# Scan state by heads in 64-row products, state update in 64-column products, decayed C without zero blocks

## The chip, the cores and the metric

One core of a Trainium2 chip runs the kernel. The metric is device time in microseconds of the whole launch. In the profile, PE is TensorE's products, PEld its weight loads, DVE is VectorE, ACT ScalarE, POOL GpSimd and SP SyncE.

## The reference, cut to what matters

The input u is 16 sequences of 1024 tokens of width 256. Each token row is normalised, and three terms are added: the row itself, a Mamba-2 layer and a feed-forward layer with weights and activations rounded to FP4. The change touches the scan of the Mamba-2 layer alone: 4 heads of 128 columns, a state of 64 rows per head, one B and one C (64 wide) shared by the heads.

```python
cum = jnp.cumsum(dtc * A, axis=2)
att = scores[..., None] * decay * dtc[:, :, None, :, :]           # scores = C B^T, decay = exp(cum_i - cum_j), i >= j
y_intra = jnp.einsum('bcijh,bcjhp->bcihp', att, xc)
states = jnp.einsum('bcln,bclh,bclhp->bchpn', Bc, dtc * decay_to_end, xc)
# over the chunks: carry = carry * chunk_decay + states
y_inter = jnp.einsum('bcln,bclh,bchpn->bclhp', Cc, jnp.exp(cum), prev_states)
```

The kernel's chunk is 128 tokens, which gives the same result as the reference's 64. After the scan, y + D x is gated with silu(z), normalised over 512 columns and multiplied by the output projection.

## The kernel before

A sequence is two blocks (h = 0 and 1) of 512 tokens, a block is 4 tiles (t = 0 to 3) of 128 tokens. `blocks` (L491) writes out the order of work of both blocks by hand in a loop over 15 sequences and once more for the last; each engine has its own `body(at, h, more)`. While the scan and the feed-forward product of block `at` run, the front half of the next block is made (`nxt`: normalisation, FP4 rounding, projections, the convolution's taps, the running sums). The first part of the next block's feed-forward (`ffn_up(nxt, 0)`), its first `scan_in` and its `log_decays` come at the end of a body.

Engines are tied by semaphores. `Signal.at(place, n)` gives a semaphore with the count that it has once the n-th piece of that block is done. The eight PSUM banks are dealt in turn to a list of jobs (L253 to L324): a job's bank is its place in the list modulo 8, and `read_by` (L472 to L489) tells which signal frees it for the next job of that bank. `bank.filled` is counted up by TensorE, `bank.emptied` waits for the signal of the job before.

What one tile's scan takes:

- `scan_in` (L668, TensorE): x of the four heads turned into token rows (bank `xtok`, L674), B and C turned (L679), and the scores as a product of 64 rows (L680) of C, which SyncE has moved to partitions 0 to 63 of `c2` (`move_c`, L534, two DMAs of 128 KB a block).
- `scan_operands` (L1438, VectorE): `xdt` = x dt, `bw` = B times the decay to the end of the tile, 4 heads of 64 columns.
- `attend` (L1120, GpSimd): `att` = scores times decay for the 4 heads (L1126), then `ce` (L1130), C times exp(cum). C lies in `c2` twice, in partitions 0 to 63 of its first half and 64 to 127 of its second, and the rest is zero. So a pair of heads, whose states lie in partitions 0 to 63 and 64 to 127 of `state`, is one product of 128 rows with 256 columns, half of them meeting zeros.
- `scan_out` (L683, TensorE): into bank `y`, for each pair the carried-state product (L694, 256 columns) and the two heads' own products (L697, 128 columns); then into bank `state` the update (L705), for each pair 128 x 256 columns, of which the two diagonal 64 x 128 parts are used.
- `with_skip` (L1453) and `carry_on` (L1464), VectorE: y plus D x in one operation of 128x512 (L1461); state = kept + new in two operations of 64 partitions (L1472 for the first tile of a sequence, L1474 else).
- `keep` (L1134, GpSimd): `kept` = state times the tile's decay (L1138). `gated` (L1107): g times silu(z) (L1111).

All these products are fp32. TensorE makes each of them in two steps, a weight load and a product each, so the trace has two records for a call in the code.

In TensorE's body `scan_out` comes after the z projections (tile 0), straight after `scan_in` of the next tile (tiles 1 and 2) and after `h_turn` (tile 3). The transposition of the next block's u (L591) follows `scan_out` of tile 1, and needs `u2n`, which ScalarE makes (L815) from VectorE's `norm_apply` (L1227). VectorE gets there by `h_to_grid` (L1432, L1435), the loop's turn if h = 0, `h_make` (L1418 to L1428), `norm_stats` (up to L1215) and `norm_second` (L1219 to L1223), which goes to GpSimd and back for a root (`root`, L1054, queued after `attend` of tile 1). `output` (L721) takes the feed-forward's down projection (L727), the sum of squares (L732) and the output projection (L736). `less_sum` (L1391) empties the bank that `output` of tile 2 needs. At the end of a block VectorE's taps (L1406) go to three silus on ScalarE (L882), which come after the gates of `ffn_up(nxt, 0)` (L846) in ScalarE's order and ahead of `decays` (L905), on which `bw` of the next block's tile 0 (L1450) waits.

## Time and profile before

| | |
|---|---|
| time before, median of 3 | 2562.53 us (2561.56 to 2563.51) |
| the profiled execution's own time | 2562.72 us |
| its span | 2561.0 us |
| granted TensorE clock over the span | 0.996 |
| PE busy | 2374.6 us (93%), 13186 records |
| PEld busy | 2019.9 us (79%) |
| DVE busy | 2099.8 us (82%) |
| ACT busy | 1419.0 us (55%) |
| POOL busy | 1436.7 us (56%) |

The set-up takes the first 100 us or so, the rest are 32 blocks. Busy time counts the records' lengths. Products overlap at their ends, so for TensorE the distance between the starts of records says more than their lengths. A row of the timeline merges like instructions that follow one another: its count is at the end, its time is from the first start to the last end, and what stands in brackets is the engine's idle time before it with what ended it.

### The profile page before, as it was taken

How to read it: one execution, taken by the hardware profiler on the slowest of the kernel's cores; microseconds unless marked ns; L12 is line 12 of the kernel's file. 1: busy time of each engine (PE TensorE's matmuls, PEld its weight loads, DVE VectorE, ACT ScalarE, POOL GpSimd, SP SyncE). 2: the span in 40 equal slices, each digit the busy share in tenths (PEclk: the TensorE clock that was granted, in tenths of full speed). 3: DMA queues.
4: the chain of work that ended last, by engine and by line, in shares of the span. 5: the costliest groups of instructions: out<-in, count | busy, mean ns of one | idle time of the engine just before them, and what ended most of it. 6: DMA issues, size and time to landing. Idle time of an engine off the chain costs nothing.

```text
span 2561.0 us, 42756 instructions
## 1 busy us (share of the span) xinstructions
PE 2374.6 (93%) x13186; PEld 2019.9 (79%) x13186; DVE 2099.8 (82%) x3782; ACT 1419.0 (55%) x2996; POOL 1436.7 (56%) x1285
## 2 busy tenths in 40 slices
PE   0599999999999999999999999999999999999998
PEld 0488788788878888888788878888888788878887
DVE  7788787887888898788897888898788888888884
ACT  0455556555656546656556555646556655556653
POOL 1056555565555566565566555556565566555555
PEclk9899999999999999999999999999999999999999
DMA  2000000000000000000000000000000000000000
GB/s 77 13 5 17 23 22 23 5 21 19 21 23 21 6 22 17 23 22 23 5 22 19 21 23 22 14 13 17 23 22 23 13 13 21 19 23 22 21 5 17
DMA packets 44438, 49.92 MB, mean 19 GB/s; under 512 B 3820, under 2 KB 39408, under 8 KB 44144
## 3 DMA queue, kind: packets, MB, share of 16 engines
q1 hardware_dynamic: 42104, 45.82, 5.9%
q8 instruction: 140, 2.29, 0.4%
q14 instruction: 154, 1.26, 0.2%
q10 hardware_dynamic: 2040, 0.54, 0.1%
HBM read 21.19 MB, written 16.78 MB: 15 GB/s over the span
## 4 chain that ended last, share of the span: by engine, by line
PE 60%; DVE 17%; issue 10%; ACT 7%; POOL 1%; DVEq 1%; ACTq 0%; POOLq 0%
PE bank L604 13%; PE bank L727 10%; PE bank L619 10%; PE bank L736 7%; DVE xcs L1406 6%; PE bank L694 3%; PE bank L697 2%; PE bank L705 2%; PE bank L591 2%; PE bank L717 2%; ACT L905 2%; DVE xv L1227 1%; ACT xqt_hi L839 1%; PE bank L643 1%; ACT arena L905 1%
## 5 line engine op out<-in xcount | busy, mean ns | idle before, releaser
L1406 DVE SCALAR_TENSOR_TENSOR xcs<-xraw,cw,xcs 128x512 f32<-128x512 f32 x480 | 415.9, 920 | 4.1 <-ACT xcs L875 3.1
L727 PE MATMUL bank<-wdown_t,ht 128*128 128x256 f32 (+1 forms) x1536 | 379.8, 389 | 14.2 <-DVE less_sum L1391 12.5
L619 PE MATMUL bank<-wgu_hi,xqt_hi 128*128 128x352 f32 x1024 | 347.8, 340 | 6.5 <-ACT arena L909 3.8
L727 PEld LDWEIGHTS bank<-wdown_t,ht 128*128 128x128 f32 (+1 forms) x1536 | 273.5, 189 | 96.7 <-issue 67.4
L619 PE MATMUL bank<-wgu_hi,xqt_lo 128*128 128x352 f32 x1024 | 331.1, 323 | 0.0
L619 PE MATMUL bank<-wgu_lo,xqt_hi 128*128 128x352 f32 x1024 | 331.0, 323 | 0.0
L846 ACT ACTIVATE sg<-bank 128x352 f32<-128x352 f32 x256 | 113.4, 464 | 299.7 <-PE bank L619 298.8
L1111 POOL TENSOR_TENSOR g<-g,arena 128x512 f32<-128x512 f32 x128 | 184.4, 1441 | 147.6 <-DVE g L1461 147.6
L1095 POOL TENSOR_TENSOR hv<-hv,hrs 128x704 f32<-128x704 f32 x128 | 177.7, 1388 | 136.8 <-DVE hrs L1428 136.8
L736 PE MATMUL bank<-wout_t,g 128*128 128x256 f32 x1024 | 252.6, 389 | 0.0
L1116 POOL TENSOR_TENSOR gsq<-gsq 128x256 f32<-128x256 f32 x128 | 105.3, 823 | 261.4 <-ACT gsq L925 261.3
L604 PE MATMUL bank<-u2t_hi,win_hi 128*128 128x512 f32 x576 | 239.8, 416 | 0.0
L1100 POOL TENSOR_TENSOR hv<-hv,hs 128x704 f32<-128x704 f32 x128 | 178.8, 1397 | 106.1 <-DVE hv L1435 106.1
L920 ACT ACTIVATE he<-hv 128x704 bf16<-128x704 f32 x128 | 101.9, 796 | 231.2 <-POOL hv L1095 231.0
L604 PE MATMUL bank<-u2t_lo,win_hi 128*128 128x512 f32 x576 | 228.5, 397 | 0.0
L604 PE MATMUL bank<-u2t_hi,win_lo 128*128 128x512 f32 x576 | 225.9, 392 | 0.0
L1104 POOL TENSOR_TENSOR rg<-rq,minus_half 128x1 f32<-128x1 f32 x128 | 98.3, 768 | 226.6 <-DVE rq L1480 226.6
L619 PEld LDWEIGHTS bank<-wgu_hi,xqt_hi 128*128 128x128 f32 x1024 | 193.9, 189 | 10.7 <-ACT arena L905 4.0
L736 PEld LDWEIGHTS bank<-wout_t,g 128*128 128x128 f32 x1024 | 184.8, 190 | 19.8
L619 PEld LDWEIGHTS bank<-wgu_lo,xqt_hi 128*128 128x128 f32 x1024 | 194.1, 190 | 1.4
L619 PEld LDWEIGHTS bank<-wgu_hi,xqt_lo 128*128 128x128 f32 x1024 | 193.6, 189 | 0.0
L1130 POOL TENSOR_TENSOR ce<-arena 128x512 f32<-128x512 f32 x128 | 185.4, 1449 | 0.0
(194 smaller groups left out, 5968.9 us busy)
## 6 DMA issues: line engine op xcount, KB each, us to landing
u_in<-in_L_attn_u SPq DMA_DIRECT2D x32, 512.0 KB, 3.5
out<-u_in SPq DMA_DIRECT2D x32, 512.0 KB, 2.9
arena<-xcs SPq DMA_DIRECT2D x64, 128.0 KB, 2.4
arena<-in_L_attn_in_proj_w SPq DMA_DIRECT2D x1, 1152.0 KB
hv<-in_L_ffn_w_down SPq DMA_DIRECT2D x1, 704.0 KB
arena<-in_L_ffn_w_gate SPq DMA_DIRECT2D x1, 640.0 KB
arena<-in_L_ffn_w_up SPq DMA_DIRECT2D x1, 640.0 KB
g<-in_L_attn_out_proj_w SPq DMA_DIRECT2D x1, 512.0 KB
```

The source lines that it names most:

```text
L604: mm = nc.tensor.matmul(banks[b][:, :], wt[:, k, col:col + P], x[:, k, :], start=(n == 0), stop=(n == 3 * KT - 1))
L619: mm = nc.tensor.matmul(banks[b][:, 0:FH], x[:, k, t * P:(t + 1) * P], wt[:, k, c0:c0 + FH], start=(n == 0), stop=(n == 3 * KT - 1))
L727: nc.tensor.matmul(banks[b][:, DIM:2 * DIM], ht[0:w, t % 2, k, :], wdown_t[0:w, k, :], start=(k == 0), stop=(k == FT - 1))
L736: mm = nc.tensor.matmul(banks[b][:, 0:DIM], g[:, t % 2, m], wout_t[:, m, :], start=(m == 0), stop=(m == ZT - 1))
L846: act.activation(sg[:, j * FH:(j + 1) * FH], banks[b][:, 0:FH], ACT.Silu).then_inc(sg_done.sem, 1)
L920: act.activation(he[:, :], hv[:, t % 2], ACT.Abs, scale=LIFT).then_inc(hc_done.sem, 1)
L1095: pool.tensor_tensor(v, v, spread(hrs[:, t % 2], HB), ALU.mult).then_inc(hv_done.sem, 1)
L1100: pool.tensor_tensor(v, v, spread(hs[:, t % 2], HB), ALU.mult).then_inc(hq_done.sem, 1)
L1111: pool.tensor_tensor(g[:, t % 2], g[:, t % 2], zs[:, :, t * P:(t + 1) * P], ALU.mult).then_inc(g_done.sem, 1)
L1116: pool.tensor_tensor(gsq[:, t % 2, 0:2], gsq[:, t % 2, 0:2], gsq[:, t % 2, 2:4], ALU.add).then_inc(gpair_done.sem, 1)
L1130: pool.tensor_tensor(ce[:, t % 2], carry[:, t].unsqueeze(2).broadcast_to((P, PAIRS, 2, P)), c2[:, :, t * P:(t + 1) * P].unsqueeze(1).broad ...
L1406: dve.scalar_tensor_tensor(out=xc[h][:, m, :], in0=xraw[:, m, j:j + BLOCK], scalar=cw[:, m, j:j + 1], in1=xc[h][:, m, :], op0=ALU.mult, op ...
```

## The change

The state's layout stays as it is: an even head of a pair in partitions 0 to 63, the odd one in 64 to 127. `c2` now holds C in both halves of the partitions and has no zeros, and `ce` is 256 columns wide instead of 512. The carried-state product is made per head, 64 rows by 128 columns, from the head's half of the partitions. The even heads' y goes to one bank (`y, t, 0`), the odd heads' y to another (`y, t, 1`), 256 columns each. The update of the state is a product of 64 columns (bw of one head) per head, written to partitions 0 to 63 or 64 to 127 of the other 256 columns of the even bank; it comes first in `scan_out`, ahead of the carried-state products and of the heads' own. `with_skip` becomes two operations of 128x256, one for each bank, and `carry_on` one of 128x256 over all partitions. The even bank is freed by `state_done` and the odd one by `yd_done`. TensorE waits for `bw` first and for `att` last. GpSimd's memset of the zeros becomes a mere count on a semaphore.

```diff
--- before.py
+++ after.py
@@ -219,12 +219,12 @@
         xcs = sb("xcs", [P, 2, XT, BLOCK])
         xc = [xcs[:, 0], xcs[:, 1]]
         xd = sb("xd", [P, ZT, BLOCK])
-        c2 = arena[:, part + part // 2:2 * part].rearrange("p (o i) -> p o i", o=2)
+        c2 = arena[:, part + part // 2:part + part // 2 + BLOCK]
         xdt = sb("xdt", [P, 2, HEADS, P])
         scm = sb("scm", [P, 2, P])
         att = sb("att", [P, 2, HEADS, P])
         bw = sb("bw", [P, 2, HEADS, STATE])
-        ce = sb("ce", [P, 2, PAIRS, 2, P])
+        ce = sb("ce", [P, 2, PAIRS, P])
         state = sb("state", [P, 2, PAIRS, P])
         kept = sb("kept", [P, PAIRS, P])
         g = sb("g", [P, 2, HEADS, P])
@@ -267,8 +267,8 @@
             job("score", t, of_next=(t == 0))
 
         def scan_out_jobs(t):
-            job("y", t)
-            job("state", t)
+            job("y", t, 0)
+            job("y", t, 1)
 
         def output_jobs(t):
             job("sumsq", t)
@@ -383,7 +383,7 @@
         raw_ready = sem("raw_ready")
         a_exp = sem("a_exp")
         sums_set = sem("sums_set")
-        c2_zero = sem("c2_zero")
+        weights_moved = sem("weights_moved")
         waited = sem("waited")
         moved = [sem("moved_by_dve"), sem("moved_by_act")]
         weight_hi = sem("weight_hi")
@@ -485,8 +485,11 @@
                 bank.read_by["up", t, j] = (h_done, 2 * t + j)
                 bank.read_by["ht", t, j] = (ht_done, 2 * t + j)
             for name, by in (("seg", decay_done), ("cum", carry_done), ("xtok", xdt_done), ("score", bw_done),
-                             ("sumsq", rq_done), ("out", out_done), ("y", yd_done), ("state", state_done)):
+                             ("sumsq", rq_done), ("out", out_done)):
                 bank.read_by[name, t] = (by, t)
+
+            bank.read_by["y", t, 0] = (state_done, t)
+            bank.read_by["y", t, 1] = (yd_done, t)
 
         def blocks(eng, body):
 
@@ -538,10 +541,10 @@
                 sp.wait_ge(*ce_done.at(at.plus(-1)))
                 sp.sem_inc(waited, 1)
                 sp.wait_ge(*scm_done.at(at.plus(-1)))
-                sp.dma_start(c2[0:STATE, 0, :], xc[h][STATE:P, XT - 1, :]).then_inc(c_moved.sem, 16)
-                sp.dma_start(c2[STATE:P, 1, :], xc[h][STATE:P, XT - 1, :]).then_inc(c_moved.sem, 16)
-
-            sp.wait_ge(c2_zero, 1)
+                sp.dma_start(c2[0:STATE, :], xc[h][STATE:P, XT - 1, :]).then_inc(c_moved.sem, 16)
+                sp.dma_start(c2[STATE:P, :], xc[h][STATE:P, XT - 1, :]).then_inc(c_moved.sem, 16)
+
+            sp.wait_ge(weights_moved, 1)
             move_c(start, 0)
 
             def body(at, h, more):
@@ -677,35 +680,34 @@
                 pe.wait_ge(*c_moved.at(at))
                 pe.wait_ge(*bank.emptied(at, "score", t))
                 nc.tensor.transpose(banks[b][:, 0:P], xc[h][:, XT - 1, cols], ident[:, :])
-                nc.tensor.matmul(banks[b][:, P:2 * P], xc[h][0:STATE, XT - 1, cols], c2[0:STATE, 0, cols],
+                nc.tensor.matmul(banks[b][:, P:2 * P], xc[h][0:STATE, XT - 1, cols], c2[0:STATE, cols],
                                  start=True, stop=True).then_inc(bank.filled_sem[b], 1)
 
             def scan_out(at, h, t):
                 first = h == 0 and t == 0
-                b = bank.of("y", t)
+                even, odd = bank.of("y", t, 0), bank.of("y", t, 1)
                 pe.wait_ge(*xdt_done.at(at, t))
-                pe.wait_ge(*att_done.at(at, t))
-                pe.wait_ge(*bank.emptied(at, "y", t))
+                pe.wait_ge(*bw_done.at(at, t))
+                pe.wait_ge(*bank.emptied(at, "y", t, 0))
+                for m in range(HEADS):
+                    c0 = (PAIRS + m // 2) * P
+                    nc.tensor.matmul(banks[even][m % 2 * STATE:(m % 2 + 1) * STATE, c0:c0 + P],
+                                     bw[:, t % 2, m], xdt[:, t % 2, m], start=True, stop=True)
+                pe.wait_ge(*bank.emptied(at, "y", t, 1))
                 if not first:
                     pe.wait_ge(*ce_done.at(at, t))
                     pe.wait_ge(*state_done.at(*before_tile(at, t)))
-                for c in range(PAIRS):
-                    if not first:
-                        nc.tensor.matmul(banks[b][:, 2 * c * P:2 * (c + 1) * P], state[:, t % 2, c],
-                                         ce[:, t % 2, c].rearrange("p o i -> p (o i)"), start=True, stop=False)
-                    for m in range(2 * c, 2 * c + 2):
-                        mm = nc.tensor.matmul(banks[b][:, m * P:(m + 1) * P], xdt[:, t % 2, m], att[:, t % 2, m],
-                                              start=first, stop=first or m % 2 == 1)
-                mm.then_inc(bank.filled_sem[b], 1)
-                b = bank.of("state", t)
-                pe.wait_ge(*bw_done.at(at, t))
-                pe.wait_ge(*bank.emptied(at, "state", t))
-                for c in range(PAIRS):
-                    two = slice(2 * c, 2 * c + 2)
-                    mm = nc.tensor.matmul(banks[b][:, 2 * c * P:2 * (c + 1) * P],
-                                          bw[:, t % 2, two].rearrange("p o n -> p (o n)"),
-                                          xdt[:, t % 2, two].rearrange("p o i -> p (o i)"), start=True, stop=True)
-                mm.then_inc(bank.filled_sem[b], 1)
+                    for m in range(HEADS):
+                        rows = slice(m % 2 * STATE, (m % 2 + 1) * STATE)
+                        nc.tensor.matmul(banks[odd if m % 2 else even][:, m // 2 * P:(m // 2 + 1) * P],
+                                         state[rows, t % 2, m // 2], ce[rows, t % 2, m // 2], start=(m < 2), stop=False)
+                pe.wait_ge(*att_done.at(at, t))
+                for m in (0, 2, 1, 3):
+                    b = odd if m % 2 else even
+                    mm = nc.tensor.matmul(banks[b][:, m // 2 * P:(m // 2 + 1) * P], xdt[:, t % 2, m], att[:, t % 2, m],
+                                          start=first and m < 2, stop=(m >= 2))
+                    if m >= 2:
+                        mm.then_inc(bank.filled_sem[b], 1)
 
             def h_turn(at, t):
                 pe.wait_ge(*hq_done.at(at, t))
@@ -1087,7 +1089,7 @@
 
             pool.wait_ge(moved[0], reads[0])
             pool.wait_ge(moved[1], reads[1])
-            pool.memset(c2[:, :, :], 0.0).then_inc(c2_zero, 1)
+            pool.sem_inc(weights_moved, 1)
 
             def h_over_scale(at, t):
                 pool.wait_ge(*hscale_done.at(at, t))
@@ -1122,13 +1124,13 @@
                 pool.wait_ge(*scm_done.at(at, t))
                 pool.wait_ge(*decay_done.at(at, t))
                 place, last = two_before(at, t)
-                pool.wait_ge(*bank.filled(place, "state", last))
+                pool.wait_ge(*bank.filled(place, "y", last, 1))
                 pool.tensor_tensor(att[:, t % 2], decay[:, t], scm[:, t % 2].unsqueeze(1).broadcast_to((P, HEADS, P)),
                                    ALU.mult).then_inc(att_done.sem, 1)
                 pool.wait_ge(*carry_done.at(at, t))
                 pool.wait_ge(*c_moved.at(at))
-                pool.tensor_tensor(ce[:, t % 2], carry[:, t].unsqueeze(2).broadcast_to((P, PAIRS, 2, P)),
-                                   c2[:, :, t * P:(t + 1) * P].unsqueeze(1).broadcast_to((P, PAIRS, 2, P)),
+                pool.tensor_tensor(ce[:, t % 2], carry[:, t],
+                                   c2[:, t * P:(t + 1) * P].unsqueeze(1).broadcast_to((P, PAIRS, P)),
                                    ALU.mult).then_inc(ce_done.sem, 1)
 
             def keep(at, h, t):
@@ -1440,7 +1442,7 @@
                 b = bank.of("xtok", t)
                 dve.wait_ge(*bank.filled(at, "xtok", t))
                 place, last = two_before(at, t)
-                dve.wait_ge(*bank.filled(place, "state", last))
+                dve.wait_ge(*bank.filled(place, "y", last, 1))
                 dve.tensor_tensor(xdt[:, t % 2], banks[b][:, :].rearrange("p (h i) -> p h i", h=HEADS),
                                   dts[:, h, t].unsqueeze(2).broadcast_to((P, HEADS, P)), ALU.mult).then_inc(xdt_done.sem, 1)
                 b2 = bank.of("score", t)
@@ -1452,26 +1454,28 @@
 
             def with_skip(at, t):
 
-                b = bank.of("y", t)
-                dve.wait_ge(*bank.filled(at, "y", t))
+                even, odd = bank.of("y", t, 0), bank.of("y", t, 1)
+                dve.wait_ge(*bank.filled(at, "y", t, 0))
+                dve.wait_ge(*bank.filled(at, "y", t, 1))
                 dve.wait_ge(*xd_done.at(at))
                 place, last = two_before(at, t)
                 dve.wait_ge(*bank.filled(place, "out", last))
                 dve.wait_ge(*gsq_done.at(place, last))
-                dve.tensor_tensor(g[:, t % 2], banks[b][:, :].rearrange("p (h i) -> p h i", h=HEADS),
-                                  xd[:, :, t * P:(t + 1) * P], ALU.add).then_inc(yd_done.sem, 1)
+                for o, b in ((0, even), (1, odd)):
+                    ins = dve.tensor_tensor(g[:, t % 2, o::2], banks[b][:, 0:PAIRS * P].rearrange("p (c i) -> p c i", c=PAIRS),
+                                            xd[:, o::2, t * P:(t + 1) * P], ALU.add)
+                ins.then_inc(yd_done.sem, 1)
 
             def carry_on(at, h, t):
 
-                b = bank.of("state", t)
-                dve.wait_ge(*bank.filled(at, "state", t))
-                psum = banks[b][:, :].rearrange("p (c o i) -> p c o i", c=PAIRS, o=2)
+                b = bank.of("y", t, 0)
+                dve.wait_ge(*bank.filled(at, "y", t, 0))
+                psum = banks[b][:, PAIRS * P:2 * PAIRS * P].rearrange("p (c i) -> p c i", c=PAIRS)
                 dve.wait_ge(*kept_done.at(at, t))
-                for odd, rows in ((0, slice(0, STATE)), (1, slice(STATE, P))):
-                    if h == 0 and t == 0:
-                        ins = dve.tensor_copy(state[rows, (t + 1) % 2], psum[rows, :, odd])
-                    else:
-                        ins = dve.tensor_tensor(state[rows, (t + 1) % 2], psum[rows, :, odd], kept[rows], ALU.add)
+                if h == 0 and t == 0:
+                    ins = dve.tensor_copy(state[:, (t + 1) % 2], psum)
+                else:
+                    ins = dve.tensor_tensor(state[:, (t + 1) % 2], psum, kept[:, :, :], ALU.add)
                 ins.then_inc(state_done.sem, 1)
 
             def rms(at, t):
```

## Rows read from the trace of the kernel before

**Rows 1.** The page, part 4: the chain that ended last, by engine.

```profile
PE 60%; DVE 17%; issue 10%; ACT 7%; POOL 1%; DVEq 1%; ACTq 0%; POOLq 0%
```

**Rows 2.** The timeline of VectorE, 1273 to 1426 us: start, us, engine, operation, [idle before].

```profile
1273.05 0.42 DVE L1450 TENSOR_TENSOR bw<-bank,arena 128x256 f32<-128x256 f32 x1 [1.36 <-ACT arena L905]
...
1348.52 0.42 DVE L1450 TENSOR_TENSOR bw<-bank,arena 128x256 f32<-128x256 f32 x1 [1.36 <-ACT arena L905]
...
1425.97 0.42 DVE L1450 TENSOR_TENSOR bw<-bank,arena 128x256 f32<-128x256 f32 x1 [1.37 <-ACT arena L905]
```

**Rows 3.** TensorE's waits over 1273.5 to 1426 us: us in total, times, longest.

```profile
PE bank L591 <- ACT u2n L815: 1.4, 1, 1.4
...
PE bank L727 <- DVE less_sum L1391: 0.8, 1, 0.8
```

**Rows 4.** The timeline of ScalarE, 1341 to 1345 us.

```profile
1341.92 0.47 ACT L846 ACTIVATE sg<-bank 128x352 f32<-128x352 f32 x1 [1.45 <-PE bank L619]
1342.48 1.95 ACT L882 ACTIVATE xcs<-xcs 128x512 f32<-128x512 f32 x3
```

**Rows 5.** The timeline of VectorE, 1337 to 1345 us.

```profile
1341.70 2.07 DVE L1406 SCALAR_TENSOR_TENSOR xcs<-xraw,cw,xcs 128x512 f32<-128x512 f32 x3
```

**Rows 6.** The timeline of TensorE's products, 1239.2 to 1242.8 us.

```profile
1239.36 0.27 PE L679 MATMUL bank<-ident,xcs 128*128 128x128 f32 x1
1239.57 0.48 PE L680 MATMUL bank<-arena,xcs 64*128 64x128 f32 x2
1239.98 0.70 PE L694 MATMUL bank<-ce,state 128*128 128x256 f32 x2
1240.52 0.61 PE L697 MATMUL bank<-att,xdt 128*128 128x128 f32 x4
...
1241.84 1.03 PE L705 MATMUL bank<-xdt,bw 128*128 128x256 f32 x4
```

**Rows 7.** The timeline of TensorE's weight loads, 1239.2 to 1253 us.

```profile
1239.57 0.29 PEld L680 LDWEIGHTS bank<-arena,xcs 64*128 64x128 f32 x2 [0.17 <-issue]
1239.98 0.30 PEld L694 LDWEIGHTS bank<-ce,state 128*128 128x128 f32 x2
...
1251.89 0.80 PEld L643 LDWEIGHTS bank<-upto,da 128*36 128x36 f32 x8 [0.36 <-issue]
1252.89 0.30 PEld L647 LDWEIGHTS bank<-da,upto 128*128 128x128 f32 x2 [0.20 <-issue]
```

**Rows 8.** Weight loads grouped by line and shape: busy us, mean ns, idle before.

```profile
L643 PEld LDWEIGHTS bank<-upto,da 128*36 128x36 f32 x256 | 25.6, 112 | 11.6 <-issue 11.6
```

**Rows 9.** The timeline of GpSimd, 1201 to 1216 us.

```profile
1201.72 1.30 POOL L1130 TENSOR_TENSOR ce<-arena 128x512 f32<-128x512 f32 x1
...
1212.83 1.27 POOL L1130 TENSOR_TENSOR ce<-arena 128x512 f32<-128x512 f32 x1
1214.21 1.01 POOL L1054 TENSOR_TENSOR rstd<-ve,minus_half 128x4 f32<-128x4 f32 x1
```

**Rows 10.** The instructions of line L1138: ns least/median/most, first and last start, shape.

```profile
L1138 POOL TENSOR_TENSOR kept<-state,arena x112: 612/667/1280, 148.8 to 2540.3; 128x256 f32<-128x256 f32 x112
```

**Rows 11.** The timeline of VectorE, 1201 to 1220 us.

```profile
1202.40 1.37 DVE L1432 SCALAR_TENSOR_TENSOR hv<-he,hv 128x704 f32<-128x704 bf16 x1
...
1207.40 0.95 DVE L1418 TENSOR_TENSOR hv<-sg,bank 128x352 f32<-128x352 f32 x2 [2.70 <-issue]
...
1213.07 1.06 DVE L1215 TENSOR_SCALAR ve<-mv 128x4 f32<-128x4 f32 x1
1215.26 0.17 DVE L1219 TENSOR_TENSOR ve<-mv,rstd 128x4 f32<-128x4 f32 x1 [1.13 <-POOL rstd L1054]
...
1215.74 0.88 DVE L1432 SCALAR_TENSOR_TENSOR hv<-he,hv 128x704 f32<-128x704 bf16 x1
```

**Rows 12.** VectorE's operations grouped by line and shape: busy us, mean ns, idle before.

```profile
L1474 DVE TENSOR_TENSOR state<-bank,kept 64x256 f32<-64x256 f32 x224 | 93.3, 417 | 1.9 <-PE bank L705 0.3
...
L1461 DVE TENSOR_TENSOR g<-bank,xd 128x512 f32<-128x512 f32 x128 | 87.1, 681 | 2.8 <-PE bank L697 2.8
```

## The prediction

> **What bounds the kernel now.** I read the page first, then the time of one sequence in the VectorE timeline, then TensorE's waits, then the timelines of the stretches around the change. The chain that ended last is 60% TensorE, 17% VectorE, 10% issue [rows 1]: no one engine bounds it, and the question is which of the 128 scan steps lie on TensorE's part. The write of bw for a block's tile 0 (L1450) marks the same place in every block [rows 2]: the stretch that ends with the second row (body with h = 1) takes 75.47 us, the one that ends with the third (body with h = 0, which follows the loop's turn) 77.45 us. A sequence is both, 152.9 us, and there are 16. In one sequence TensorE waits 1.4 us at L591, for u2n, and 0.8 us at L727, for less_sum, once each, both with h = 0 [rows 3]. With h = 1 it runs from L664 to the end of the feed-forward products of the next block without a wait of either kind, so all four scan steps of that body count there. With h = 0 the steps of tiles 0 and 1 have 1.40 us of cover, and those of tiles 2 and 3 have 0.82 us. At the end of TensorE's stretch ScalarE gets its gate products at 1341.9 and starts three silus at 1342.48, while VectorE's last three taps run from 1341.70 to 1343.77 [rows 4, 5]. The third silu could start 1.3 us after the first, and starts at about 1343.8 with the last tap; so TensorE has 0.19 us of slack there and no more.
>
> **TensorE's products.** In the timeline of a tile [rows 6] L694's first pair of records has its first weights by 1240.09 (a load of 0.11 us, below) and L697 begins at 1240.52: 0.43 us for two records of 256 columns, 0.215 each. The carried-state products have four of them, 0.86 us, and so has the state update (L705), 0.86. The heads' own products (L697) are records of 128 columns: four in 0.61 us, which counts the last one to its end, 0.27 long; so 0.11 each, and 0.88 us for eight. The change leaves L697 as it is. State update and carried-state products become eight records each of 128 columns: 8 x 109 = 0.87 us if one follows the other, as now, and 4 x 109 = 0.44 us if those of the two halves run entirely beside one another. No row shows a record in the other half, so these are my bounds for each.
> Which is nearer? A weight load starts when the product before it starts, and a 128-column load that nothing hides takes 0.11 us: the second load of L680 or L694 follows 0.11 us after the first (0.29 or 0.30 for two of 0.19) [rows 7]. A head's second product in its half is followed at once by the other half's load. In the state update this load has 64 columns; a 36-column load reads 112 ns [rows 8] where a 128-column one reads 0.19 us, 0.85 ns a column, so 64 columns take 54 ns less than 108, 54 ns. The other half's product can then begin 54 ns after its forerunner. Taken for the state update: 4 x (109 + 54) = 0.65 us, 0.22 less than before. In the carried-state products the load has 128 columns, 108 ns, as long as the product: taken 0.87 us, no gain.
>
> **Change of shape.** L679 starts at 1239.36; the two 64-row products of L680 follow, and the weights of L694 are loaded at 1239.98 and take 0.11 more: 0.73 us for three records that need 0.33 [rows 6, 7]. That is 0.20 us for each of two changes of shape, 0.09 before the load and the exposed load of 0.11. The eight 36-column products of L643 take 1.00 us from their first load to the load of L647 [rows 7]: 0.87 of products, 0.03 of load, and 0.09 again. So a change into the 64-column form costs 0.09 + 0.054 = 0.144, out of it or out of the 64-row form 0.20. Before, tiles 1 and 2 have two changes (into and out of L680); now they have four, in which out of L680 turns into 64 columns: + 0.34. Tile 3, and tile 0 with h = 1, have no L680 just ahead: + 0.144 + 0.20 + 0.20 = + 0.54. Tile 0 with h = 0 has no carried-state product: + 0.34.
> With the 0.22 gained, TensorE's step is + 0.12 for tiles 1 and 2, + 0.32 for tile 3 and for tile 0 with h = 1, + 0.12 for tile 0 with h = 0. With h = 1 a block is + 0.88; with h = 0 it is + 0.24 before L591 and + 0.44 after it.
> The rows show the wait for the array to empty at each change of shape. The Trainium skill, TensorEngine Tiling (Array Packing), Key Properties, says the same of a change of mode, and there the trace agrees at 0.09 us. The same section says that different tiles load weights and multiply in parallel; by that the two kinds of product would take 0.44 us each, which is the second case below.
>
> **GpSimd and VectorE.** The product ce shrinks from 128x512, 1.27 to 1.30 us [rows 9], to 128x256. The nearest row is kept (L1138) of that size, 612 ns at least and 667 in the median [rows 10], so I take 0.65 us, a gain of 0.64. It matters where VectorE stands behind it. With h = 0, ce runs from 1201.72 to 1203.02, and L1432, begun at 1202.40, takes 1.37 us instead of some 0.88 (its length at 1215.74) [rows 11]: 0.47 goes. Then ce of tile 1 runs from 1212.83 to 1214.10; L1215, four columns wide, takes 1.06 us to 1214.13, and the root L1054 queued behind ce starts at 1214.21, for which L1219 waits 1.13 us [rows 9, 11]. With the shorter ce both are 0.63 sooner (all but 0.01 of what it gains). Between the two, L1418 waits 2.7 us for issue after the loop's turn [rows 11], which moves with it. All that follows up to u2n is in order on VectorE, so u2n is ready 1.10 us sooner with h = 0. TensorE can use 1.40 - 0.24 = 1.16, so all of it. With h = 1 TensorE is the later one and it brings nothing.
> Bounds: 0 if ce costs as much as now or VectorE's delay has another cause, 1.40 by TensorE's cover.
> The carry-on is two 64x256 operations of 417 ns, and becomes one; with skip is one 128x512 of 681 ns and becomes two of 128x256 [rows 12]. All three new ones have 256 columns, so I take 417 ns for each: 1.25 us instead of 1.52. That is - 0.26 a tile, and - 0.52 for tiles 2 and 3, which lie in the stretch where VectorE runs without a gap. In it less_sum comes after tile 2 alone, so it is 0.26 sooner. Bounds for a tile: 0 (two halves as dear as the one operation that is saved besides) and 0.42 (one operation less).
> Moved waits: TensorE now waits for bw ahead of att, which is later on GpSimd anyway; the transpose of tile 2 now waits for the carry-on (at most 0.4 us later, with h = 0, within the cover of 1.40). The two 128 KB DMAs on SyncE are the same. The memset that goes is set-up work beside the weights' handling, once: nothing.
>
> **The sum for a sequence.** h = 0: L591 moves by - 1.10. From there TensorE reaches L727 at - 1.10 + 0.44 - 0.82 = - 1.48, less_sum is there at - 1.10 - 0.26 = - 1.36, the later of the two. With the slack of 0.19 the silus end 1.55 sooner, and VectorE's taps, at - 1.10 - 0.52 = - 1.62, are ahead of that. h = 1: + 0.88 - 0.19 = + 0.69. Together - 0.86 us, in 15 sequences - 13 us (the first has no turn before it). Against the profiled execution's 2562.7 us (span 2561.0) that is 2550; the median before, 2562.5, is the same within 0.2.
>
> **The rivals.**
> Halves wholly side by side: both kinds of product 0.44. Then tiles 1 and 2 are - 0.50, tile 3 and tile 0 with h = 1 - 0.30. h = 1: TensorE - 1.79, VectorE - 0.80 - 0.52 = - 1.32, which decides; h = 0: less_sum decides, - 1.55. That is - 2.9 a sequence, - 43 us, 2520. With the state update alone at 0.44 it is - 0.11 and - 1.55, - 25 us, 2538. For it: nothing in the two halves shares rows and bank. Against it: each load follows the product ahead of it in every row.
> Halves in turn: both 0.87. Then h = 1 is + 1.76 - 0.19 = + 1.57. With h = 0, + 0.68 leaves 0.72 before L591, and after it - 0.72 + 0.88 - 0.82 - 0.19 = - 0.85. Together + 0.72, + 11 us, 2574: slower. It decides from the point where TensorE's step grows by more than about 0.33 us a tile. For it: all records now follow in turn.
> Every change of half empties the array as a change of shape does: three times 0.144 and three times 0.20 a tile on top, + 1.03. h = 1 is + 5.7, h = 0 + 2.7, + 125 us, 2688. Against it: the shape stays the same from head to head.
> No relief from GpSimd: u2n is not sooner. h = 0 is then - 0.26 - 0.19 = - 0.45 by less_sum, h = 1 + 0.69, + 4 us, 2566: no change.
>
> **How the numbers follow.** Forecast 0.40, side by side 0.20, halves in turn 0.19, emptied at every half 0.08, no relief 0.13. Some 0.2% (5 us) can be told from no change here. Faster is the forecast but for 0.02 of it, and side by side: 0.58. Same is that 0.02 and no relief: 0.15. Slower is 0.19 + 0.08 = 0.27. The range takes in the halves in turn at its top and side by side at its bottom, each with a few us for the bounds: 2516 to 2578, leaving out the emptied array.
>
> **What would show it.** The step after the change in TensorE's timeline: starts of the records of the 64-column products (109 ns within a head, 54 from head to head), of the 64-row products (109 throughout), loads 0.09 us late at three places. ce near 0.65 us; L1215 and L1432 shorter with h = 0; L591's wait near 0.06 us or gone; L727's wait gone; the blocks 76.2 (h = 1) and 75.9 us (h = 0). The prediction is wrong if the half changes cost something the rows don't show, if L591's wait stays at 1.4, or if the wait for the silus goes back to VectorE.

## The result and the profile after

The changed kernel takes 2530.05 us in the median of four runs (2527.83 to 2531.92), the kernel before beside it 2562.9 (2561.56 to 2563.51): a ratio of 0.9875, 95% interval 0.9863 to 0.9887. That is 32 us less, where 13 were forecast. The span of the profiled execution is 2528.8 us. Lines of the changed kernel are 2 to 4 higher than before: `h_to_grid` is L1434 and L1437, `ce` L1132, `bw` L1452, less_sum L1393.

The page, part 4, answers to [rows 1]:

```profile
PE 65%; DVE 15%; issue 8%; ACT 6%; POOL 1%; DVEq 1%; ACTq 0%; POOLq 0%
```

The timeline of VectorE, the same three marks as [rows 2]:

```profile
1257.47 0.42 DVE L1452 TENSOR_TENSOR bw<-bank,arena 128x256 f32<-128x256 f32 x1 [1.37 <-ACT arena L907]
...
1332.08 0.42 DVE L1452 TENSOR_TENSOR bw<-bank,arena 128x256 f32<-128x256 f32 x1 [1.37 <-ACT arena L907]
...
1408.49 0.42 DVE L1452 TENSOR_TENSOR bw<-bank,arena 128x256 f32<-128x256 f32 x1 [1.37 <-ACT arena L907]
```

The block with h = 1 takes 74.61 us (75.47 before), the one with h = 0 76.41 (77.45). Both are shorter, by 0.86 and 1.04. The mark of the second block lies at 199.9 us (202.4 before), that of the last at 2463.7 (2494.3): 28 of the 32 us fall between them, the rest in the set-up with the first block and behind the last mark.

TensorE's waits over that sequence (1257.6 to 1408.4 us) answer to [rows 3]:

```profile
PE bank L729 <- DVE less_sum L1393: 1.9, 2, 1.0
PE bank L594 <- ACT u2n L817: 1.3, 1, 1.3
```

The wait for u2n is still there (1.3 us here, 1.3 to 1.9 from sequence to sequence), and the one for less_sum has grown from 0.8 us once to 0.9 and 1.0 us, once in each block. TensorE now waits more for VectorE's results, in a kernel that is faster. Its products in the timeline, tile 2, answer to [rows 6]:

```profile
1226.01 0.27 PE L682 MATMUL bank<-ident,xcs 128*128 128x128 f32 x1
1226.21 0.48 PE L683 MATMUL bank<-arena,xcs 64*128 64x128 f32 x2
1226.63 0.66 PE L694 MATMUL bank<-xdt,bw 128*64 128x128 f32 x8
1227.21 0.72 PE L702 MATMUL bank<-ce,state 64*128 64x128 f32 x8
1227.86 1.16 PE L707 MATMUL bank<-att,xdt 128*128 128x128 f32 x8
1228.85 2.95 PE L729 MATMUL bank<-wdown_t,ht 128*128 128x256 f32 x12
```

From L694 to L702 it is 0.58 us, which holds a change of shape (0.144 by the prediction) and so 0.44 for eight records of the state update; from L702 to L707 0.65, less 0.20, 0.45 for the carried state. That is four slots of 0.11 us for eight records: the two halves run side by side. Record by record, the two halves' products start 7 ns apart (1226.896 and 1226.903), and the next pair 0.109 us after them; the first products of L702 start 0.20 us after the last ones of L694, and the second ones 0.21 after the first, as the prediction's price for a change of shape has it. The step from L682 to L729 is 2.84 us; before it was 3.35 (from 1239.36, [rows 6], to the first L727 at 1242.71). TensorE's step fell by 0.51 us.

GpSimd and VectorE around the start of a sequence, first GpSimd's timeline, which answers to [rows 9], then VectorE's, which answers to [rows 11]:

```profile
1187.10 0.74 POOL L1132 TENSOR_TENSOR ce<-arena 128x256 f32<-128x256 f32 x1
...
1198.29 0.73 POOL L1132 TENSOR_TENSOR ce<-arena 128x256 f32<-128x256 f32 x1
1199.12 1.02 POOL L1056 TENSOR_TENSOR rstd<-ve,minus_half 128x4 f32<-128x4 f32 x1
```

```profile
1187.79 0.88 DVE L1434 SCALAR_TENSOR_TENSOR hv<-he,hv 128x704 f32<-128x704 bf16 x1
...
1192.85 0.95 DVE L1420 TENSOR_TENSOR hv<-sg,bank 128x352 f32<-128x352 f32 x2 [3.25 <-issue]
...
1198.52 0.52 DVE L1217 TENSOR_SCALAR ve<-mv 128x4 f32<-128x4 f32 x1
```

L1434 is 0.49 us shorter, as forecast, but the loop's turn behind it takes 3.25 instead of 2.70 us, and L1420 starts where it did, 11.8 us after the mark. L1217 fell from 1.06 to 0.52.

The place that the prediction did not look at is tile 3. The timeline of both engines, first of the kernel before, then of the changed one:

```profile
1246.80 1.13 DVE L1432 SCALAR_TENSOR_TENSOR hv<-he,hv 128x704 f32<-128x704 bf16 x1
1247.13 1.95 POOL L1130 TENSOR_TENSOR ce<-arena 128x512 f32<-128x512 f32 x1
...
1247.96 1.87 DVE L1435 SCALAR_TENSOR_TENSOR hv<-he,hv 128x704 f32<-128x704 bf16 x1
...
1249.05 1.95 POOL L1111 TENSOR_TENSOR g<-g,arena 128x512 f32<-128x512 f32 x1
```

```profile
1232.06 1.12 DVE L1434 SCALAR_TENSOR_TENSOR hv<-he,hv 128x704 f32<-128x704 bf16 x1 [0.40 <-ACT he L922]
1232.39 1.37 POOL L1132 TENSOR_TENSOR ce<-arena 128x256 f32<-128x256 f32 x1
1233.21 1.30 DVE L1437 SCALAR_TENSOR_TENSOR hv<-he,hv 128x704 f32<-128x704 bf16 x1
...
1233.73 1.93 POOL L1113 TENSOR_TENSOR g<-g,arena 128x512 f32<-128x512 f32 x1
```

The two engines take turns. L1432 is running, so ce waits for it and reads 1.95 us instead of 1.3; L1435 then waits for ce and reads 1.87 instead of 0.88. After the change ce reads 1.37, its own 0.73 and its wait, and L1437 1.30: 0.57 us less, and about as much (0.55) in the block with h = 1.

### The profile page after: what moved, and what is told of

Its sections match the earlier page's. It is cut to its first block, busy times and chain, and to the rows that moved or that the text cites. A ratio compares the mean times of both kernels' runs of the same rounds, so it can differ in the third digit from the quotient of the medians.

```text
span 2528.8 us, 44623 instructions
## 1 busy us (share of the span) xinstructions
PE 2329.2 (92%) x14146; PEld 1959.4 (77%) x14146; DVE 2041.4 (81%) x3782; ACT 1419.3 (56%) x2996; POOL 1352.8 (53%) x1284
## 4 chain that ended last, share of the span: by engine, by line
PE 65%; DVE 15%; issue 8%; ACT 6%; POOL 1%; DVEq 1%; ACTq 0%; POOLq 0%
PE bank L607 13%; PE bank L622 11%; PE bank L729 11%; PE bank L738 7%; DVE xcs L1408 5%; PE bank L707 4%; PE bank L702 2%; PE bank L594 2%; PE bank L694 2%; PE bank L719 2%; DVE xv L1229 2%; ACT L907 2%; PE bank L677 1%; PE bank L734 1%; PE bank L646 1%
## 5 line engine op out<-in xcount | busy, mean ns | idle before, releaser
L1408 DVE SCALAR_TENSOR_TENSOR xcs<-xraw,cw,xcs 128x512 f32<-128x512 f32 x480 | 435.4, 960 | 3.1 <-ACT xcs L877 3.1
L729 PE MATMUL bank<-wdown_t,ht 128*128 128x256 f32 (+1 forms) x1536 | 382.9, 391 | 27.7 <-DVE less_sum L1393 26.9
L729 PEld LDWEIGHTS bank<-wdown_t,ht 128*128 128x128 f32 (+1 forms) x1536 | 273.5, 191 | 102.3 <-issue 73.9
L1420 DVE TENSOR_TENSOR hv<-sg,bank 128x352 f32<-128x352 f32 x256 | 122.8, 514 | 60.0 <-issue 46.2
```

The source lines that it names most:

```text
L729: nc.tensor.matmul(banks[b][:, DIM:2 * DIM], ht[0:w, t % 2, k, :], wdown_t[0:w, k, :], start=(k == 0), stop=(k == FT - 1))
L1408: dve.scalar_tensor_tensor(out=xc[h][:, m, :], in0=xraw[:, m, j:j + BLOCK], scalar=cw[:, m, j:j + 1], in1=xc[h][:, m, :], op0=ALU.mult, op ...
L1420: dve.tensor_tensor(hv[:, t % 2, j * FH:(j + 1) * FH], sg[:, j * FH:(j + 1) * FH], banks[b][:, 0:FH], ALU.mult).then_inc(h_done.sem, 1)
```

## The experiments

The theories. **Port**: the gain comes from the shorter ce, which lets VectorE go sooner. **TensorE**: from its shorter step. **VectorE**: from its own fewer operations.

**1. Only ce made smaller, in the kernel before.**

```diff
-                pool.tensor_tensor(ce[:, t % 2], carry[:, t].unsqueeze(2).broadcast_to((P, PAIRS, 2, P)),
-                                   c2[:, :, t * P:(t + 1) * P].unsqueeze(1).broadcast_to((P, PAIRS, 2, P)),
+                pool.tensor_tensor(ce[:, t % 2, :, 0], carry[:, t],
+                                   c2[:, 0, t * P:(t + 1) * P].unsqueeze(1).broadcast_to((P, PAIRS, P)),
```

The rest of the edit sets all of ce to zero once, in the set-up. What the kernel leaves out is the carried-state term of the odd heads.

> The kernel before with one thing changed: GpSimd's ce of a tile is written for the even heads alone, 128x256 instead of 128x512 (the other half stays at zero, so the carried-state term of the odd heads is left out of the output). TensorE's products and VectorE's operations are those of before. My theory (port): most of the 32 us that the change saved come from the shorter ce, which leaves VectorE sooner; then this kernel takes 2535 to 2545 us, 18 to 28 less than before, with ce near 0.73 us, the first operation of h_to_grid behind it near 0.9 us and the second one of tile 3 near 1.3 instead of 1.9 us. TensorE theory (the gain comes from its shorter scan step) and VectorE theory (from the carry-on in one operation): no difference, 2561 to 2564 us.

Measured 2534.04 us (2531.72 to 2534.37), ratio 0.9889 (0.9874 to 0.9904): 28 of the 32 us by this alone. Its marks, VectorE's timeline:

```profile
1259.17 0.42 DVE L1451 TENSOR_TENSOR bw<-bank,arena 128x256 f32<-128x256 f32 x1 [1.37 <-ACT arena L905]
...
1333.83 0.42 DVE L1451 TENSOR_TENSOR bw<-bank,arena 128x256 f32<-128x256 f32 x1 [1.37 <-ACT arena L905]
...
1410.29 0.42 DVE L1451 TENSOR_TENSOR bw<-bank,arena 128x256 f32<-128x256 f32 x1 [1.37 <-ACT arena L905]
```

74.66 and 76.46 us: the blocks of the changed kernel within 0.05, with TensorE's old products. Of the 4 us that are left, 0.05 a block make over 1, and 2.5 lie ahead of the second block's mark and behind the last one. So TensorE's products did not decide the block with h = 1 before either. Where its cover was is seen at the end of that block, in the timeline of ScalarE, which answers to [rows 4]:

```profile
1327.72 0.47 ACT L846 ACTIVATE sg<-bank 128x352 f32<-128x352 f32 x1 [1.47 <-PE bank L619]
1328.09 1.66 ACT L882 ACTIVATE xcs<-xcs 128x512 f32<-128x512 f32 x3
```

The gates are 68.55 us behind the mark (68.87 before), and the three silus take 1.66 us instead of 1.95. A silu of 0.62 us lets the next begin after 0.52 (1.66 less 0.62, halved); in [rows 4] they were spaced by VectorE's taps. From the start of the gates to the end of the third silu it is 2.03 us, and was 2.51. That is 0.32 us of TensorE's cover ahead of the gates and 0.48 behind, where the prediction had 0.19. The 0.32 stands in no list of TensorE's waits. Most of it is in the timeline of the weight loads before, as issue: from the first L705 (1332.68) to the first L727 (1333.76) TensorE took 1.08 us instead of 0.87. Who ends that wait is seen in VectorE's timeline of the kernel before, shown second:

```profile
1333.73 1.38 PEld L727 LDWEIGHTS bank<-wdown_t,ht 128*128 128x128 f32 x7 [0.43 <-issue]
```

```profile
1333.44 0.17 DVE L1391 TENSOR_SCALAR less_sum<-bank 128x16 f32<-128x16 f32 x1
```

less_sum ends at 1333.61 and L727 starts at 1333.76, 0.15 us behind it. With h = 0, where the list of waits names less_sum, it is the same 0.15 (1258.15 and 1258.30). So in the kernel before TensorE waited for less_sum with h = 1 too, for 0.2 us, and VectorE was the later one in both blocks. With less_sum 1.18 us sooner, in this experiment, L727 follows L705 without that wait, and from there to the gates it is TensorE that sets the end of the block: its cover of 0.8 us is used up.

**2. The whole change, with ce at its old size.**

```diff
-                pool.tensor_tensor(ce[:, t % 2], carry[:, t],
-                                   c2[:, t * P:(t + 1) * P].unsqueeze(1).broadcast_to((P, PAIRS, P)),
+                pool.tensor_tensor(ce[:, t % 2], carry[:, t].unsqueeze(1).broadcast_to((P, 2, PAIRS, P)),
+                                   c2[:, t * P:(t + 1) * P].unsqueeze(1).unsqueeze(1).broadcast_to((P, 2, PAIRS, P)),
```

The rest of the edit makes ce two copies wide and lets TensorE read the first.

> The changed kernel with ce at its old size: GpSimd writes the 128x256 twice in one operation of 128x512, TensorE reads the first copy. Port theory: most of the gain is lost, 2550 to 2560 us, ce near 1.3 us, the second h_to_grid of tile 3 back at 1.8 us or more. TensorE theory and VectorE theory: as the changed kernel, 2530 us within 3.

Measured 2563.01 us (2560.3 to 2564.1), ratio to the kernel before 1.0004 (0.9995 to 1.0013). The products side by side, the one carry-on and the two halves of with_skip are all in it, and together they give nothing: the blocks take 75.46 and 77.5 us, as before (75.44 and 77.45). Ahead of the second block's mark and behind the last one the profiled execution is 3.4 us shorter, so that is about what the rest of the change is worth besides ce. Part of it is given back to TensorE's clock: four falls to the lower level lengthen four blocks with h = 0 by some 0.3 us each (granted clock 0.994 over the span, 0.991 to 0.995 in the other executions, 0.996 before). That is a few us at most, not a hidden 28. TensorE's gain has become waiting; the whole span's line of its waits for less_sum, before, here and after, in this order (three kernels):

```profile
PE bank L727 <- DVE less_sum L1391: 12.5, 16, 0.8
```

```profile
PE bank L729 <- DVE less_sum L1393: 43.6, 31, 1.6
```

```profile
PE bank L729 <- DVE less_sum L1393: 26.9, 28, 1.1
```

**3. The halves in turn.**

```diff
-                for m in range(HEADS):
+                for m in (0, 2, 1, 3):
```

in both loops of `scan_out`.

> The changed kernel with the heads of the state update and of the carried-state products in the order 0, 2, 1, 3 instead of 0, 1, 2, 3, so that two heads of one partition half follow one another and only the middle two overlap. If the halves run side by side as the trace says, eight records then take some 7 slots of 0.11 us instead of 4, 0.33 us more for each of the two kinds, 0.66 a tile, 2.6 a block. Theory that VectorE and GpSimd decide both blocks: TensorE has that much to spare in most places, so 2530 to 2545 us, of which nothing ahead of tile 2. TensorE theory (its step sets the end): 0.66 x 4 x 32 = 84 us more, or some 40 if only the steps with h = 1 count.

Measured 2529.41 us (2528.27 to 2530.05): no difference. But it does not test TensorE's spare time, since the products stayed where they were. The lines by form, first after, then this kernel:

```profile
L694 PE MATMUL bank<-xdt,bw 128*64 128x128 f32 x1024 | 84.2, 285 | 0.0
L702 PE MATMUL bank<-ce,state 64*128 64x128 f32 x896 | 80.1, 297 | 0.0
```

```profile
L694 PE MATMUL bank<-xdt,bw 128*64 128x128 f32 x1024 | 85.0, 285 | 0.0
L702 PE MATMUL bank<-ce,state 64*128 64x128 f32 x896 | 80.9, 297 | 0.0
```

Over 128 steps the state update is busy 0.8 us longer, 6 ns a step, where 0.33 us a step was expected. The order in which the two halves' heads are written does not matter over this distance: the odd half starts though the two heads of the even half stand ahead of it in the program. What TensorE's step is worth is therefore shown by experiments 1 and 2, not by this one.

**4. The carry-on in two operations again.**

```diff
-                if h == 0 and t == 0:
-                    ins = dve.tensor_copy(state[:, (t + 1) % 2], psum)
+                for rows in (slice(0, STATE), slice(STATE, P)):
+                    if h == 0 and t == 0:
+                        ins = dve.tensor_copy(state[rows, (t + 1) % 2], psum[rows])
...
```

The addition for the other tiles is split in the same way.

> The changed kernel with the carry-on again as two operations of 64 partitions, 0.4 us more of VectorE a tile. VectorE theory (its fewer operations bring the gain): 0.4 us a tile come back wherever VectorE runs without a gap, 25 us or more if two of four tiles count, so 2550 to 2560 us. Port theory (its waits for GpSimd's port take up what a shorter operation ahead of them saves): nearly nothing, 2530 to 2536 us.

Measured 2537.15 us (2536.45 to 2539.26), ratio 0.9903 (0.9888 to 0.9918): 7 us more, between the two expectations. The block with h = 1 is unchanged and the one with h = 0 takes 76.95 us. There VectorE comes 0.4 us later to h_to_grid of tile 3, where it had started 0.33 us ahead of ce, and loses the race, in the timeline of both engines:

```profile
1388.17 0.73 POOL L1132 TENSOR_TENSOR ce<-arena 128x256 f32<-128x256 f32 x1
...
1388.25 1.40 DVE L1434 SCALAR_TENSOR_TENSOR hv<-he,hv 128x704 f32<-128x704 bf16 x1
...
1388.87 1.94 POOL L1113 TENSOR_TENSOR g<-g,arena 128x512 f32<-128x512 f32 x1
...
1389.69 1.87 DVE L1437 SCALAR_TENSOR_TENSOR hv<-he,hv 128x704 f32<-128x704 bf16 x1
```

L1434 now waits for ce and L1437 for gated, where in the changed kernel L1434 went first. A third of a microsecond of VectorE decides who meets whom. In the other tiles, and with h = 1 in all four, the longer carry-on is taken up by the next wait: norm_apply's first operation, behind the carry-on of tile 0 with h = 0, reads 0.80 us instead of 1.35. Experiment 1, which has the two operations too, kept its place ahead of ce and its 76.46 us, so the carry-on in one operation is worth the 7 us only beside the other changes.

**5 and 6. Which ce counts.** The kernel of 2 with ce narrow in some tiles only:

```diff
+                copies = 1 if t in (0, 1) else 2
```

and `(3,)` for tile 3 alone.

> The changed kernel with ce at 128x512 for tiles 2 and 3 and at 128x256 for tiles 0 and 1, the two of which the prediction counted a relief. By the prediction's steps (1.10 us before L591 with h = 0, nothing elsewhere) these two tiles bring it all: 15 x 1.1 = 16 us below the kernel with all ce wide (2563), 2547. By what the traces show now (0.50 us at L1217 with h = 0, some 0.2 with h = 1, the relief of tile 0 lost at the loop's turn): 10 us below, 2553.

> The changed kernel with ce at 128x512 for tiles 0, 1 and 2 and at 128x256 for tile 3 alone. By the prediction's steps no wait of VectorE hangs on the ce of tile 3: 2563 us, as with all ce wide. By the traces the second h_to_grid operation behind it is shorter by 0.56 us in both blocks: 30 x 0.56 = 17 us below, 2546.

Measured 2550.23 us (2547.66 to 2553.42) with tiles 0 and 1, and 2544.16 (2544.05 to 2546.5) with tile 3. `copies` is how many copies of ce are written. Against the 2563.01 of experiment 2 that is 12.8 and 18.9, together 31.7 us, and all four tiles give 33.0 (2563.01 less 2530.05). By block, against 77.5 (h = 0) and 75.46 (h = 1), tiles 0 and 1 give 0.52 and 0.36 us, tile 3 gives 0.55 and 0.53, and the changed kernel 1.10 and 0.85. The two relief points are separate and add up, tile 2 adds nothing that can be seen, and the larger one is the tile that the prediction left out.

**7 and 8. The longest wait for GpSimd taken away.** da (L1380) stands 1.7 us behind x_times_scale in every block. It is put between the two x_to_grid operations, in the changed kernel and in the kernel before:

```diff
-                    x_to_grid(nxt)
-                    steps_end(nxt, other)
+                    x_to_grid(nxt, lambda: steps_end(nxt, other))
```

> The changed kernel with VectorE's steps_end (the product da, L1380) put between the two operations of x_to_grid instead of behind them, so that da no longer waits 1.7 us for the end of GpSimd's x_times_scale, which starts when x_to_grid has ended. If VectorE's chain with its waits for GpSimd sets the end, this gives at least the 0.9 to 1.0 us that TensorE waits for less_sum in each block, 27 us or more below 2530, so 2490 to 2503. Rival: another operation takes the wait over (the h_to_grid operation that follows then stands behind x_times_scale itself), or TensorE decides: 2527 to 2533.

> The same move in the kernel before. If TensorE decides with h = 1 there, as the prediction had it, only h = 0 can gain, at most the 0.8 us of its wait for less_sum: 12 us, 2550 or more. If VectorE decides in both blocks already in the kernel before, the gain is the same as on the changed kernel up to TensorE's cover with h = 1. Rival (the wait is taken over by the next operation): 2559 to 2563.

Measured 2531.88 us (2531.41 to 2532.36) and 2563.53 (2561.56 to 2564.37): nothing, in either. The rival held. VectorE's timeline after, and with early da:

```profile
1297.50 2.03 DVE L1380 TENSOR_TENSOR da<-dts,a_bc 128x16 f32<-128x16 f32 x2
1299.44 0.88 DVE L1434 SCALAR_TENSOR_TENSOR hv<-he,hv 128x704 f32<-128x704 bf16 x1
1300.35 0.89 DVE L1437 SCALAR_TENSOR_TENSOR hv<-he,hv 128x704 f32<-128x704 bf16 x1
```

```profile
1297.72 0.28 DVE L1382 TENSOR_TENSOR da<-dts,a_bc 128x16 f32<-128x16 f32 x2
...
1299.95 2.51 DVE L1439 SCALAR_TENSOR_TENSOR hv<-he,hv 128x704 f32<-128x704 bf16 x1
```

da is free, and the second h_to_grid waits in its place, 2.51 instead of 0.89. Moving this VectorE operation out of its wait for GpSimd moved the wait. Making GpSimd's operation shorter, as with ce, took it away.

**9. GpSimd's operations in halves.**

```diff
-                pool.tensor_tensor(g[:, t % 2], g[:, t % 2], zs[:, :, t * P:(t + 1) * P], ALU.mult).then_inc(g_done.sem, 1)
+                for m in (0, 2):
+                    ins = pool.tensor_tensor(g[:, t % 2, m:m + 2], g[:, t % 2, m:m + 2], zs[:, m:m + 2, t * P:(t + 1) * P], ALU.mult)
+                ins.then_inc(g_done.sem, 1)
```

and h_times_scale and x_times_scale alike.

> The changed kernel with three of GpSimd's operations made in two halves each: gated (L1113) in 128x256, h_times_scale (L1102) in 128x352, x_times_scale (L1076) in 128x512. If a VectorE operation waits for the end of the one GpSimd operation that it meets, the waits shrink with the pieces: the first tap, da and the third norm_apply are shorter by 0.5 us or more each, and a block by 0.5 to 1 us, 2500 to 2515. Rival (early da showed it for one place: the wait is handed on to the next operation that meets GpSimd, since GpSimd's work is as long as before or longer): 2528 to 2535.

Measured 2523.37 us (2521.34 to 2524.2), ratio 0.9844 (0.983 to 0.9857): 6.7 us below the changed kernel, clear of the rival and short of the expectation. In the block with h = 1 norm_apply's four operations take 2.97 us instead of 3.69, and da 1.15 instead of 2.03, but the next h_to_grid 1.75 instead of 0.88. VectorE is 0.8 us ahead until the taps, which then meet GpSimd one after the other, and 0.3 is left at the end. So the waits became shorter only in part, and some were handed on.

**10 to 12. Two other orders, and the best together.** VectorE's output of tile 0 ahead of steps_in; GpSimd's x_times_scale behind h_times_scale of tile 2; and the latter with the halves of 9.

```diff
                 if more:
                     x_scales(nxt)
-                    steps_in(nxt)
                 output(at, h, 0)
+                if more:
+                    steps_in(nxt)
```

```diff
-                if more:
-                    x_times_scale(nxt)
                 h_times_scale(at, 2)
+                if more:
+                    x_times_scale(nxt)
```

> The changed kernel with VectorE's output of tile 0 (0.9 us, reads PSUM and meets no wait) ahead of steps_in, so that it fills the time in which dtn now waits 1.2 us for GpSimd's x_over_scale. If VectorE's chain sets the end and what is filled in is not itself kept waiting, steps_out starts when ScalarE's dte is there, 0.45 us sooner than now: 30 x 0.45 = 13 us below 2530, 2517. Rival (TensorE, or the next wait for GpSimd behind it, decides): 2527 to 2533.

> The changed kernel with GpSimd's x_times_scale behind h_times_scale of tile 2 instead of ahead of it. There VectorE runs h_make, xdt, bw and with_skip, which were never longer beside GpSimd in the trace. So da no longer waits 1.7 us, and the operation that took the wait over with early da does not meet x_times_scale either. If VectorE's chain sets the end: 0.5 to 1.0 us a block (the next meeting, the third h_to_grid with h_over_scale, takes the rest), 2500 to 2515. If TensorE decides or the next meetings take it all: 2527 to 2533.

> The two edits that moved the time alone, together: GpSimd's gated, h_times_scale and x_times_scale in halves, and x_times_scale behind h_times_scale of tile 2. Halves took 6.7 us off the changed kernel, the late x_times_scale 3.1. If both take away waits that VectorE's chain has at different places: 2520 us (2530 less 10). If the block is then held by what TensorE delivers (with the late x_times_scale h_make already waited 0.63 us for it), the second adds nothing to the first: 2523 within 2.

Measured 2530.52 us (2529.12 to 2531.48) with the early output. dtn waits less, and what is gained is lost at once to two waits for ScalarE, 0.28 us for dte and 0.23 for xe; VectorE's timeline of the second:

```profile
1293.29 1.23 DVE L1245 SCALAR_TENSOR_TENSOR xv<-xe,xv 128x1024 f32<-128x1024 bf16 x1 [0.23 <-ACT xe L822]
```

The late x_times_scale: 2526.94 us (2526.23 to 2528.41), 3 us less; the executions of the two kernels just overlap, but the block with h = 1 is 0.2 us shorter throughout. da is free and h_to_grid too, 1.8 us sooner, and then h_make stands at the gates, made from TensorE's product:

```profile
1295.20 0.27 DVE L1380 TENSOR_TENSOR da<-dts,a_bc 128x16 f32<-128x16 f32 x2
1295.38 0.88 DVE L1434 SCALAR_TENSOR_TENSOR hv<-he,hv 128x704 f32<-128x704 bf16 x1
1296.30 0.89 DVE L1437 SCALAR_TENSOR_TENSOR hv<-he,hv 128x704 f32<-128x704 bf16 x1
1297.83 0.95 DVE L1420 TENSOR_TENSOR hv<-sg,bank 128x352 f32<-128x352 f32 x2 [0.64 <-ACT sg L848]
```

That takes 0.7 of the 1.8 us. Half a microsecond more goes at L1426 of h_make, which reads 0.86 instead of 0.37 beside the moved x_times_scale, against the expectation that h_make does not get longer there, 0.4 at h_to_grid of tile 3, which waits longer for ScalarE's he, and 0.2 is left at the end.

Both together: 2523.02 us (2521.86 to 2523.38), ratio 0.985 (0.9836 to 0.9863), the same as 9 alone. Up to tile 3 VectorE is 1.15 us ahead of experiment 9; there it waits for ScalarE's he, 1.46 us instead of 0.40, and the lead is gone but for 0.1:

```profile
1300.99 1.12 DVE L1442 SCALAR_TENSOR_TENSOR hv<-he,hv 128x704 f32<-128x704 bf16 x1 [1.46 <-ACT he L922]
```

This and 9 are the fastest kernels of the study.

## Why the prediction was right and wrong

The direction and the operation were right: what shortens the kernel is GpSimd's ce, through VectorE. The size was not: 32 us instead of 13. Two steps failed. The first is "with h = 1 TensorE is the later one and it brings nothing", with 0.19 us of slack: VectorE was the later one, by 0.8 us. The second is the ce of tile 3, which the sum has at nothing without a reason: it gives 19 us. That the direction came out right is in part luck, for on the path that was priced (1.10 us a sequence with h = 0) only half of it came, and most of the gain lies where the prediction had none or a loss. In its own steps:

- **TensorE's products** (0.65 us taken for the state update, 0.87 for the carried state): measured 0.44 and 0.45. The case of the halves side by side was right here. The Trainium skill, TensorEngine Tiling (Array Packing), Key Properties, states that different tiles load weights and multiply in parallel, and the trace agrees at 0.44. The argument that each load follows the product ahead of it was drawn from rows in which no record lies in the other half; it does not carry over to two halves.
- **Changes of shape** (0.144 and 0.20): 0.20 is what the starts of the records show from L694 to L702, and with 0.144 and 0.20 the records come out at 0.44 in both kinds, so they held.
- **What TensorE's step is worth** (+ 0.88 in h = 1, + 0.44 behind L591 in h = 0): nothing, in either kernel. Experiment 1 has the old step and the new block lengths, experiment 2 the new step and the old ones. With h = 1 it was + 0.69 forecast and - 0.86 measured. The prediction took from the list of waits that TensorE does not wait for less_sum there; it did, for 0.2 us, and the silus were held by VectorE's taps. Its cover was 0.8 us instead of 0.19.
- **The side-by-side case as a whole** gave - 43 us and was also off: its - 1.32 in h = 1 counted 0.52 of VectorE's shorter operations, which did not reach the end, and 0.80 for which it shows no row; up to u2n VectorE is 0.24 us sooner there in the trace.
- **ce** (0.65): 0.73. **L1432** (- 0.47): - 0.49, but "the loop's turn moves with it" was wrong, the turn grew by as much and took it. **L1215** (- 0.63): - 0.54, and what it gave came through. So 1.10 in h = 0 was 0.5. With h = 1 the same two tiles gave 0.36 in experiment 5, where the prediction had nothing.
- **Missed**: ce of tile 3 and the second h_to_grid, 0.55 to 0.57 us in each block. By experiment 6 this is 19 us. The prediction followed VectorE to u2n only, and never asked of the other two ce of a block who stands beside them.
- **VectorE's shorter operations** (- 0.26 a tile, - 0.52 in the later stretch): 0.07 us more than it was for with_skip, 0.43 less for carry_on, and of this the next wait took nearly all; at tile 3 it is the 0.40 in front of L1434. Experiment 4 values one carry-on at 7 us, for the one tile where it changes who comes first.
- **L727's wait gone, L591's near 0.06 us**: the first grew instead, in both blocks, and the second stayed at 1.3 to 1.9, since TensorE gets there sooner as well, and in most sequences by more than u2n.

In all: h = 0 was forecast at - 1.55 and came at - 1.04, h = 1 at + 0.69 and came at - 0.86.

The waiting itself is seen in the rows: L1435 reads 1.87 us beside a ce that ends at 1249.08 and 0.89 where none is near, and it shrinks with ce (1.30); operations that read PSUM keep their length (in all tiles of the kernel before with_skip takes 673 to 692 ns, carry_on 402 to 429 an operation, bw 406 to 426). The Trainium skill, SBUF — State Buffer, "SBUF: two separate sides", describes it as an exclusive lock: VectorE and GpSimd have one pair of ports in common, which a VectorE operation needs if it has two SBUF inputs or runs in a mode that uses both ports, and the one that comes second waits for the whole instruction of the other. The trace agrees with that; which port it is, no run here shows.

## What to carry to other kernels

Before costing a shorter operation on GpSimd, list every VectorE operation that runs beside it and is longer than the shortest of its line, in all tiles, not only in the stretch where a TensorE wait is seen. Whether an engine without waits is the bound is read from a place where it hands over: if the next engine's operations are spaced by a third engine, as the silus were by the taps, it has cover that no list of waits shows. And such a wait was removed by shortening the operation that holds the other engine up (experiments 1, 5 and 6), and in part by dividing it (9); moving the VectorE operation that waits handed the wait to the next (7 and 8).

## What was not expected of the hardware

**The loop's turn has its own time.** VectorE's next instruction starts 11.8 us behind the mark whether it reaches the turn at 9.1 or at 8.6 us; the wait reads 2.70 us in the one case and 3.2 in the other, in experiment 1 too, where TensorE's code is the old one. What sets the end was not tried.

**The halves are free of each other's order.** Two heads of one half written ahead of the other half cost 6 ns a step (experiment 3).

**Waits of 1.7 to 1.9 us were followed by a fall of TensorE's clock**, three times in the steady part of the span after, never in that of the span before, where the same wait (for u2n) is 1.4 us. The timeline of TensorE there, and then windows of it (us, PE busy, granted clock, DMA share, GB/s):

```profile
1208.97 1.84 PE L594 MATMUL bank<-ident,u2n 128*128 128x128 f32 x8 [1.90 <-ACT u2n L817]
1210.61 3.91 PE L729 MATMUL bank<-wdown_t,ht 128*128 128x256 f32 x12
```

```profile
1208.97:1209.90 0.93, 0.93 (x5) 0.59 0.00 0
1209.90:1214.50 4.60, 4.60 (x18) 0.71 0.02 4
```

The level fell to the lower one (1.2 of 2.4 GHz) for part of both stretches and was back behind them; L594's eight products take 1.84 us instead of 1.09, and L729's twelve 3.91 instead of 2.95. The block around it takes 76.50 us against 76.41: TensorE's spare time covers nearly all of it. In experiment 2 four such falls lengthened their blocks by some 0.3 us each. Three other waits of 1.8 to 1.9 us in the span after were followed by no fall, so the wait's length alone does not decide.
